# Two of six gathered attention heads become dense, with dense heads in pairs, streamed tables, buffers by parity, and a small GpSimd clear after every second gather

### What does this kernel compute?

```python
# x: (32, 128 tokens, 64); 8 heads; 64 x 64 product keys = 4096 rows of a table per head
q = (x @ Wq_pk).reshape(b, n, 2, HEADS, 32)
sim = einsum('pbnhd,pkhd->pbnhk', q, pk_keys)         # 2 x 64 scores per token and head
scores, idx = top_k(sim, 16)
score = scores[0][..., :, None] + scores[1][..., None, :]
index = idx[0][..., :, None] + 64 * idx[1][..., None, :]
final_scores, pk_idx = top_k(score, 16)               # the best 16 pairs
weights = softmax(final_scores)
kv = sum over the 16 of weights * table[head, index]  # 128 wide: a key and a value
# then causal attention over the 128 tokens with these keys and values, per head, and Wo, added to x
```

### Which lines change?

- Heads 4 and 5 become dense too: 64 gathers in a pass instead of 96, four dense heads instead of two, and heads are taken in the order 0 to 7.
- A dense unit is one chunk of 128 rows for a pair of heads (2 pairs x 32 chunks = 64 units) where it was two chunks of one head (32 groups). Scores are split into three bf16 parts (`d_top`, `d_mid`, `d_low`), and one bf16 0/1 matrix serves scores and ranks.
- The tables of heads 6 and 7 lie in SBUF as before; those of heads 4 and 5 are streamed from HBM for every pass, in 8 pieces through a ring of 4.
- `weight`, `x2` and `res` have two buffers by the parity of the pass, in place of copies made between passes. The gather buffer has two heads instead of three.
- After every second gather GpSimd clears `idle`, a tile of 256 columns, having waited for the clear before.
- The lists in `AT` (the order of all engines' steps) are new, and more of the dense units run in the next pass (30 of 64; before 14 of 32).

```diff
-DENSE = (6, 7)
+DENSE = (4, 5, 6, 7)
 ND = len(DENSE)
 NG = HEADS - ND
-ORDER = (0, 1, 2, 3, 6, 4, 5, 7)
 CHUNKS = NKEY * NKEY // P
-GROUPS = CHUNKS // 2
-DIAG = (0, 1, 2, 3, 4, 5)
+PAIRS = ND // 2
+UNITS = PAIRS * CHUNKS
+PIECE = 4
+PIECES = CHUNKS // PIECE
+RING = 4
...
-SUMS_LATE = 2
-SCORES_LATE = 5
-DENSE_LATE = 14
-NGB = 3
+SCORES_LATE = 4
+DENSE_LATE = 30
+NGB = 2
...
+        d_top = sb("d_top", [P, 2, ND, P], BF16)
+        d_mid = sb("d_mid", [P, ND, P], BF16)
+        d_low = sb("d_low", [P, ND, P], BF16)
+        d_rem = sb("d_rem", [P, ND * P])
+        sel = sb("sel", [P, CHUNKS, P], BF16)
+        tab = sb("tab", [P, 2, CHUNKS, P])
+        ring = sb("ring", [P, RING, 2, PIECE, P])
...
+        weight = sb("weight", [P, 2, NG, TOPK])
         got = sb("got", [P, NGB, TOPK, P])
         diag = sb("diag", [P, TOPK, P])
+        idle = sb("idle", [P, 256])
...
+            def load_tables(b, pieces):
+                for j in pieces:
+                    if j >= RING:
+                        sp.wait_ge(s_d_sum, b * UNITS + (j - RING + 1) * PIECE)
+                    elif not isinstance(b, int) or b > 0:
+                        sp.wait_ge(s_d_sum, (b - 1) * UNITS + (j - RING + PIECES + 1) * PIECE)
+                    sp.dma_start(ring[:, j % RING, :, :, :],
+                                 table[DENSE[0] * NKEY * NKEY:DENSE[2] * NKEY * NKEY, :].rearrange(
+                                     "(i p c) d -> p i c d", i=2, c=CHUNKS)[:, :, j * PIECE:(j + 1) * PIECE, :]).then_inc(s_tab[j % RING], 16)
...
             def gathers(b):
                 for h in range(NG):
-                    if h % HALF == 0:
-                        wait_apart(pool, s_rows, b * 2 + h // HALF + 1)
+                    if h == 0:
+                        wait_apart(pool, s_rows, b + 1)
+                        if isinstance(b, int) and b == 0:
+                            pool.wait_ge(s_sel, 1)
                     g = h % NGB
                     if h >= NGB or b > 0:
                         past, at = (b, h - NGB) if h >= NGB else (b - 1, h - NGB + NG)
-                        wait_apart(pool, s_q_ps, past * HEADS + ORDER.index(at) + 1)
+                        wait_apart(pool, s_q_ps, past * HEADS + at + 1)
                     for k in range(TOPK):
                         pool.indirect_dma_start(got[:, g, k, :], None, table,
                                                 bass.IndirectOffsetOnAxis(ap=rows[:, h * TOPK + k:h * TOPK + k + 1], axis=0)
                                                 ).then_inc(s_got[g], 16)
+                        if k % 2:
+                            paces = (b * NG + h) * TOPK // 2 + k // 2
+                            if paces:
+                                pool.wait_ge(s_paced, paces)
+                            nc.gpsimd.memset(idle[:, :], 0.0).then_inc(s_paced, 1)
...
             def pair_scores(b, u):
                 if u > 1:
-                    pe.wait_ge(s_d_w, b * ND * GROUPS + u - 1)
-                i, c = u // GROUPS, 2 * (u % GROUPS)
-                for k in range(2):
-                    mm(pair_bank[u % 2][:, k * P:(k + 1) * P], sel[:, c + k, :], d_in[:, i, :], start=True, stop=True)
-                for k in range(2):
-                    last = mm(pair_bank[u % 2][:, (2 + k) * P:(3 + k) * P], sel_rank[:, c + k, :], d_rank[:, i, :], start=True, stop=True)
-                last.then_inc(s_pairs, 1)
+                    pe.wait_ge(s_d_w, b * UNITS + u - 1)
+                c, two = u % CHUNKS, slice(u // CHUNKS * 2, u // CHUNKS * 2 + 2)
+                both, scores = pair_bank[u % 2][:, :], pair_bank[u % 2][:, 0:2 * P]
+                mm(both, sel[:, c, :], d_top[:, :, two, :].rearrange("k s i t -> k s (i t)"), start=True, stop=False)
+                mm(scores, sel[:, c, :], d_mid[:, two, :].rearrange("k i t -> k (i t)"), start=False, stop=False)
+                mm(scores, sel[:, c, :], d_low[:, two, :].rearrange("k i t -> k (i t)"), start=False, stop=True).then_inc(s_pairs, 1)
...
             def table_sum(b, u):
                 yield f"v{u}"
-                i, c = u // GROUPS, 2 * (u % GROUPS)
-                pe.wait_ge(s_d_w, b * ND * GROUPS + u + 1)
-                if c == 0 and (i or not isinstance(b, int) or b > 0):
-                    pe.wait_ge(s_kvd, b * ND + i)
-                for k in range(2):
-                    last = mm(acc_bank[:, i * P:(i + 1) * P], tab[:, i, c + k, :], d_w[:, u % 2, k, :],
-                              start=c + k == 0, stop=c + k == CHUNKS - 1)
+                pair, c = u // CHUNKS, u % CHUNKS
+                if pair == 0 and c % PIECE == 0:
+                    j = c // PIECE
+                    pe.wait_ge(s_tab[j % RING], (b * (PIECES // RING) + j // RING + 1) * 16)
+                pe.wait_ge(s_d_w, b * UNITS + u + 1)
+                if c == 0 and (not isinstance(b, int) or b > 0):
+                    pe.wait_ge(s_kvd, b * PAIRS + pair + 1 - PAIRS)
+                if c == 0:
+                    mm(acc_bank[:, 2 * pair * P:(2 * pair + 2) * P], const("neg_iota", 0, 1).broadcast_to([P, P]), cst[:, 0:2 * P],
+                       start=True, stop=False)
+                for i in range(2):
+                    rows_of = ring[:, c // PIECE % RING, i, c % PIECE, :] if pair == 0 else tab[:, i, c, :]
+                    last = mm(acc_bank[:, (2 * pair + i) * P:(2 * pair + i + 1) * P], rows_of, d_w[:, u % 2, i, :],
+                              start=False, stop=c == CHUNKS - 1 and i == 1)
                 last.then_inc(s_d_sum, 1)
...
                     yield "dc"
                     act.wait_ge(s_d_ps, cur + 1)
-                    if isinstance(cur, int) and cur == 0:
-                        act.wait_ge(s_loaded_3, 16 * len(LOADS_3))
-                        a(sel_rank[:, :, :].rearrange("p c t -> p (c t)"), sel[:, :, :].rearrange("p c t -> p (c t)"), ACT.Copy)
-                    a(d_in[:, :, :].rearrange("p i t -> p (i t)"), pair_bank[0][:, 0:ND * P], ACT.Copy)
-                    a(d_rank[:, :, :].rearrange("p i t -> p (i t)"), pair_bank[0][:, ND * P:2 * ND * P], ACT.Copy).then_inc(s_d_in, 1)
-                    yield from groups(cur, range(ND * GROUPS - DENSE_LATE))
+                    a(d_top[:, 0, :, :].rearrange("p i t -> p (i t)"), pair_bank[0][:, :], ACT.Copy).then_inc(s_d_top, 1)
+                    a(d_top[:, 1, :, :].rearrange("p i t -> p (i t)"), pair_bank[1][:, :], ACT.Copy)
+                    yield "dm"
+                    act.wait_ge(s_d_rem, cur + 1)
+                    a(d_mid[:, :, :].rearrange("p i t -> p (i t)"), d_rem[:, :], ACT.Copy).then_inc(s_d_mid, 1)
...
-                        last = a(diag[:, k, :], const("ident"), ACT.Copy, scale=weight[:, h, k:k + 1])
+                        last = a(diag[:, k, :], const("ident"), ACT.Copy, scale=weight[:, b % 2, h, k:k + 1])
...
-                yield "rows"
-                rows_to_gpsimd(b, HALF, NG)
...
+                    yield "dr"
+                    vec.wait_ge(s_d_top, cur + 1)
+                    tt(d_rem[:, :], pair_bank[0][:, :], d_top[:, 0, :, :].rearrange("p i t -> p (i t)"), ALU.subtract).then_inc(s_d_rem, 1)
+                    yield "dl"
+                    vec.wait_ge(s_d_mid, cur + 1)
+                    tt(d_low[:, :, :].rearrange("p i t -> p (i t)"), d_rem[:, :], d_mid[:, :, :].rearrange("p i t -> p (i t)"),
+                       ALU.subtract).then_inc(s_d_in, 1)
+                    yield from groups(cur, range(UNITS - DENSE_LATE))
             def groups(b, which):
                 for u in which:
                     yield f"w{u}"
...
-                cp(res_h[:, :], res[:, :])
-                cp(x2_h[:, :], x2[:, :]).then_inc(s_handed, 1)
```

More of the change, by code:

```diff
@@ L325, in tower @@
         s_fexp2 = sem("s_fexp2")
-        s_weight2 = sem("s_weight2")
+        s_sel = sem("s_sel")
+        s_tab = [sem(f"s_tab{i}") for i in range(RING)]
         s_d_ps = sem("s_d_ps")
+        s_d_top = sem("s_d_top")
+        s_d_rem = sem("s_d_rem")
+        s_d_mid = sem("s_d_mid")
         s_d_in = sem("s_d_in")
@@ L387, in tower @@
         R2 = {k: n for n, k in enumerate((
[L388 to L391, removed]
+            "top8", "rep", "top16", "idx", "cands", "fin8", "rep_f", "fin16", "shift", "rep_d", "chosen", "depth", "code0", "code1",
+            *(f"{step}{i}{k}" for i in range(ND) for k in range(2) for step in ("miss", "dist")), "fsum", "shifted"), 1)}
         NROUTE, NSECOND = len(R), len(R2)
@@ L415, in group_hops @@
         def group_hops(u):
-            last = u == ND * GROUPS - 1
+            last = u == UNITS - 1
             return ([(f"p{u + 1}", 1.2)] if not last else []) + (
-                [(f"v{u - 1}", 0.9)] if u else []) + ([(f"k{u - 1}", 0.4)] if u and u % GROUPS == 0 else []) + (
+                [(f"v{u - 1}", 0.9)] if u else []) + ([(f"k{u - 1}", 0.4)] if u and u % CHUNKS == 0 else []) + (
                 [(f"x{u}", 0.6), (f"w{u}", 0.8)]) + ([(f"v{u}", 0.9), (f"k{u}", 0.4)] if last else [])
```

(83 more changed lines are left out.)

129 lines of the change are left out of this document (55 added, 74 removed), and 44 rows, old and new, of the table AT.

### What does the profiler show before the change?

The page is one execution under the profiler, slowest core; times in us unless marked ns, Lnnn a source line. Parts: engine busy times, 40 slices in busy tenths (PEclk is TensorE's granted clock), DMA queues, the critical chain, the costliest instruction groups (busy, mean ns, idle before and its releaser), DMA issues.

```text
span 4198.2 us, 76828 instructions
## 1 busy us (share of the span) xinstructions
PE 3804.1 (91%) x24098; PEld 3037.0 (72%) x24098; DVE 2886.4 (69%) x13437; ACT 2756.7 (66%) x8034; POOL 2972.1 (71%) x3079
## 2 busy tenths in 40 slices
PE   5689999999999999999999999999999999999877
PEld 2357777777777777777777777777777777777766
DVE  2376776777676777777677777777776767777761
ACT  3256666776676676677667667766766766776543
POOL 0157777777777777777777777777777777777776
PEclk7579999999988999899999999999999889999998
DMA  3012112122111211112222221222122112122111
GB/s 110 9 38 53 52 52 53 52 54 53 52 51 52 53 51 52 51 51 54 53 54 53 54 53 53 54 53 54 53 54 53 51 52 53 51 54 53 52 53 44
DMA packets 110250, 220.53 MB, mean 53 GB/s; under 512 B 55752, under 2 KB 56176, under 8 KB 109584
## 3 DMA queue, kind: packets, MB, share of 16 engines
q0 software_dynamic: 98304, 201.52, 18.2%
q1 hardware_dynamic: 11536, 14.08, 1.1%
HBM read 214.36 MB, written 1.05 MB: 51 GB/s over the span
## 4 chain that ended last, share of the span: by engine, by line
PE 51%; ACT 25%; POOL 10%; DVE 8%; issue 5%; DMA 0%; SPq 0%; DVEq 0%; POOLq 0%; ACTq 0%
PE bank L837 11%; POOL got L612 10%; PE bank L667 7%; PE bank L798 7%; ACT diag L1041 6%; PE bank L820 5%; ACT L863 3%; PE bank L682 3%; PE bank L655 2%; ACT d_exp L1015 2%; PE bank L847 2%; PE bank L848 2%; PE bank L652 2%; PE bank L800 1%; ACT h L880 1%
## 5 line engine op out<-in xcount | busy, mean ns | idle before, releaser
L612 POOL DMA_INDIRECT got<-in_table,rows x3072 | 2970.9, 967 | 1205.1 <-issue 922.8
L1041 ACT ACTIVATE diag<-cst,weight 128x128 f32<-128x128 f32 x3072 | 956.3, 395 | 19.5 <-PE bank L837 16.1
L837 PE MATMUL bank<-diag,got 128*128 128x128 f32 x6144 | 784.8, 289 | 34.3 <-DMA got<-in_table,rows 19.5
L837 PEld LDWEIGHTS bank<-diag,got 128*128 128x128 f32 x6144 | 748.3, 203 | 75.0 <-issue 52.5
L1472 DVE SCALAR_TENSOR_TENSOR d_w<-bank,d_exp 128x256 f32<-128x256 f32 x1024 | 431.2, 422 | 508.5 <-ACT d_exp L1015 237.8
L798 PE MATMUL bank<-d_in,sel 128*128 128x128 f32 x4096 | 715.7, 301 | 37.6 <-DVE d_w L1472 36.7
L820 PE MATMUL bank<-d_w,tab 128*128 128x128 f32 x4096 | 715.9, 300 | 0.0
L798 PEld LDWEIGHTS bank<-d_in,sel 128*128 128x128 f32 x4096 | 590.1, 207 | 118.8 <-issue 64.9
L820 PEld LDWEIGHTS bank<-d_w,tab 128*128 128x128 f32 x4096 | 580.8, 205 | 45.6 <-issue 22.8
L1015 ACT ACTIVATE d_exp<-bank 128x256 f32<-128x256 f32 x1024 | 371.4, 372 | 118.8 <-PE bank L800 111.6
L667 PE MATMUL bank<-h,conv_w 128*128 128x512 f32 (+2 forms) x1024 | 340.4, 480 | 20.4 <-DVE h L1152 11.7
(11 more groups left out here) (285 smaller groups left out, 6322.0 us busy)
## 6 DMA issues: line engine op xcount, KB each, us to landing
got<-in_table,rows POOLq DMA_INDIRECT x3072
sel<-in_pairs SPq DMA_DIRECT2D x1, 2048.0 KB, 10.7
wave<-in_x SPq DMA_DIRECT2D x32, 50.0 KB
cst<-in_consts SPq DMA_DIRECT2D x1, 1059.0 KB, 7.0
mlp<-in_mw SPq DMA_DIRECT2D x1, 1024.0 KB, 9.2
out_h<-res_o SPq DMA_DIRECT2D x32, 32.0 KB
conv_w<-in_w SPq DMA_DIRECT2D x1, 512.0 KB, 3.5
conv_w<-in_w SPq DMA_DIRECT2D x2, 256.0 KB, 3.9
```

Source lines behind the costliest of these rows:

```text
L612: pool.indirect_dma_start(got[:, g, k, :], None, table, bass.IndirectOffsetOnAxis(ap=rows[:, h * TOPK + k:h * TOPK + k + 1], axis=0)).then ...
L837: last = mm(kvt_ps, got[:, h % NGB, k, :], diag[:, k, :], start=k == 0, stop=k == TOPK - 1)
L1041: last = a(diag[:, k, :], const("ident"), ACT.Copy, scale=weight[:, h, k:k + 1])
```

### What were the times without the change?

| | |
|---|---|
| time, median of 3 runs | 4237.49 us (4219.72 to 4259.62) |
| time of the profiled execution | 4199.98 us |
| its span | 4198.2 us |
| TensorE (PE) busy | 3804.1 us, 91% |
| GpSimd (POOL) busy | 2972.1 us, 71% |
| VectorE (DVE) busy | 2886.4 us, 69% |
| ScalarE (ACT) busy | 2756.7 us, 66% |
| granted TensorE clock, mean | 0.912 |
| DMA | 53 GB/s mean |

### Did it help?

New time over old: 1.1187, so slower.

The changed kernel takes 4712.1 us (median of 10 runs, 4710.26 to 4721.24) against 4242.62 us for the kernel before on the same chip: the ratio is 1.1187, 95% interval 1.1147 to 1.1227. (The medians alone give 1.111; the ratio is over fast executions alone, and some of the kernel before ran over 1.5% above its fastest.) The forecast was 4130 us, so it was wrong in its direction too. The spans of the two profiled executions are 4714.5 and 4198.2 us, 516 us apart.

A forecast was written before the change was run, and what follows sets the result against it. With GpSimd's queue relieved, TensorE and VectorE, near 110 us each in fixed order, were to bound the pass; some 14 us of waits made 124 us in full passes, and the end saved about 100 us: 4130 us, range 3960 to 4390.

The forecast's parts named there:

- GpSimd paces the kernel: Steady passes before the change: 96 gathers at 1.27 us fill 122 of 123.8 us, so GpSimd's queue sets the pass.
- The work of each engine: Per pass after the change: TensorE about 110 us, VectorE about 108, ScalarE near 88, GpSimd about 97 with clears.
- from about 93 to 110 us at the full clock: TensorE's work a pass, matmul columns counted at start-to-start rates: dense units add, dropped gather matmuls subtract, a gain of 17 us.
- Two engines near 110 us and some 14 us of waits, so 124 us a pass: Full passes after the change: TensorE and VectorE in fixed order, plus 14 us of waits and half-clock stretches, take 124 us.
- The last passes save about 100 us: End of the kernel: last passes have no tokenizer and no gather queue holding them at 122 us, saving about 100 us.
- The way to slower: 64 hand-overs among three engines might cost more waiting: 133 us a pass, about 4400 us; slower was given 0.33.

### Why was the prediction wrong?

The kernel became slower by 11.9%, since a pass takes 140.0 us instead of 123.8. The main cause, as far as the runs show it: the change took work from an engine that did not set the pass and gave more to those that do. With 30 of 96 gathers taken out of the kernel before, and nothing put in their place, the time is 4170 for 4208 us and the steady pass 123.7 for 123.8 us. So nothing was to be won in the pass from shorter gathers, and what the added dense heads cost where the other engines are full is loss. That this cost makes up the whole loss is not shown: taking the added distances, half of the gathers and the added units' columns out of the changed kernel returned 256 of 470 us. By TensorE's rows, 10.7 of the 16.2 us that a pass grew are more busy time (116.5 to 127.2 us), and 5.5 are more idle time (7.3 to 12.8 us).

**"GpSimd paces the kernel": wrong, and this is the step that failed.** The gathers and their issue filled 1967 of 2000 us, and the prediction took the fullest queue for the limit. The other engines, each working through one fixed order with waits on each other, needed the same 124 us. The chain of waits of the kernel before said so: TensorE 51%, ScalarE 25%, GpSimd 10%. A queue that is full and yet holds 10% of the chain is a neighbour of the limit. (The chain is no price either: in the changed kernel GpSimd holds 23% of it, and halving its gathers returned 1.5% of the time.) The Trainium skill ("Perfetto Trace Analysis", section "Identifying the Most-Contended Engine") takes the engine with the highest occupancy, the time spent executing, as the most contended, and goes by weight loads for TensorE. By that count GpSimd had 75% of the 2000 us and TensorE's weight loads 76%, so it did not single out GpSimd; the 98% come from adding the issue between gathers, which was the prediction's own step.

**The work of each engine: right where rows show it.** VectorE was forecast at 108 us a pass and shows 107.0; ScalarE 88 and 88.8; a dense unit on TensorE 0.9 us and 0.88. A clear costs 0.33 us, less than the 0.5 us assumed. TensorE's "from about 93 to 110 us at the full clock" stands in no row; its busy time, 116.5 us before, is 127.2 us after, already more than the pass of before. The prediction set the 116 us aside, as the modelled ends of matmuls overlap.

**"Two engines near 110 us and some 14 us of waits, so 124 us a pass": wrong, and this is the term that was too small: a pass took 140.0 us, with 33 us beside VectorE's work.** No row stood behind the 14 us. VectorE had 34 us of idle time a pass beside its 90 us of work in the kernel before, and it has 33 us beside 107 us now. Work was added to one fixed order, and the waits did not shrink to make room: 17 us more of VectorE's work, and 16 us more of pass. The windows of one pass suggest why, though no experiment shifted the load to test it: it is uneven. In one stretch of 42 us VectorE is busy for 40.3 us, with the distances of four heads; in another of 47 us it has 28.8 us of work, while GpSimd gathers two heads (with only two buffers it had stood idle for 40.5 us just before) and TensorE and ScalarE work at 43.5 and 38.6 us. The largest sum over a pass does not give the pass where the engines are full in turn.

**What each addition is worth.** Of the 470 us between the two medians, leaving out the clears returned 55 us; half of the gathers, with their clears, 72 us; the added heads' distances 120 us; two of three score matmuls 23 us, which is no more than the kernel before moved between measurements; cutting the added heads' units to 8 columns nothing. No single engine's relief returned more than half of the work it took away, and in the windows another engine stands close behind (where VectorE is busy for 40.3 of 42 us, TensorE is for 37.1). Distances, half the gathers and the units together returned 256 us.

**"The last passes save about 100 us": wrong.** 32 passes of 16.2 us more are 518 us, and the spans differ by 516. Nothing was saved at the end. That the gather queue holds the end was right in part: with 30 of 96 gathers taken out of the kernel before, its profiled execution ended 35 us sooner, 28 of them behind the last pass's first product.

**The way to slower** was named (64 hand-overs among three engines, 133 us a pass, 4400 us) and too small. Whether hand-overs are a cause is open. What was forecast if they alone set the time came true with one of three score matmuls left (over 4650 us; 4690 measured) and with the added units on 8 columns (over 4600; 4741), and failed narrowly with half of the gathers out as well (over 4600; 4586) and with the distances out too (over 4500; 4456). In the steady passes TensorE waits for VectorE's product ahead of a unit's scores for 4.8 us a pass, for 0.3 us before, so this wait makes up 4.5 of the 16.2 us on TensorE; what the other engines' waits add is not known. But in the stretch of the units on 8 columns, with half of the gathers out, TensorE was not idle but busy for 52.5 of 56.5 us, at a clock of 0.77 instead of 1.00.

**Open.** About 215 to 235 us of the loss remain with all three reliefs. That kernel still has 64 hand-overs through three engines for 32, the new order of steps and two gather buffers for three, and its mean granted clock was 0.860 (changed kernel 0.968, before 0.912). None of these was tried by itself, so their shares are not known. Its pass is 9 us longer than that of the kernel before (132.7 us); by TensorE's rows 5 of them are busy time (121.7 us for 116.5), at the lower clock, and 4 are idle time. A third gather buffer for the changed kernel was not tried either.

### What carries over to other kernels?

Before work is moved off an engine, take a third of that work out and time the kernel: if the time stays, the engine is full but not the limit, and moving its work elsewhere gains nothing by itself. Where engines run fixed orders, read the load in windows along one pass, not as a sum: a step is dear in the stretch where its engine is full, and may be free in another. And if the relief of one engine returns half or less, look for the second limit in the same stretch and lift both, and compare the granted clock before judging the relief.

### What did the hardware show that was not expected?

TensorE's clock took back what lighter units should have saved. In the gather stretch of the changed kernel the granted clock was 1.00 (2.4 GHz); with the units there cut to 8 columns it was 0.76 (part of the stretch at 1.2 GHz), TensorE waiting for gathers in between, and one sum of a head's 16 gathered tiles took 5.68 us where one had taken 3.81. The Trainium skill ("TensorE: Matmul & The Clock Gate", section "HAM oscillation — how this bites in real kernels") describes TensorE falling back to the slow clock as it waits for DMA between pieces of work. The 0.76 beside the longer waits would agree, but such waits are not needed here: with half of the gathers out as well, TensorE no longer waited for gathered tiles in the steady passes, and the clock in the stretch of the small units was still 0.77, where it was 1.00 with the units whole. The lighter units are what the two kernels have in common.

A GpSimd clear between two gathers costs less than its duration: the gather after it starts 0.17 us after the clear's end, where it starts 0.30 us after a gather, so 0.33 us of clearing adds about 0.19 us (1.44 us from start to start for 1.25).
